# A flamingo block on eight cores: the high half of the transposed context as a packed bf16 tile of its own

## The diff under test

The float32 transposed context has one landing place instead of two. Its high half becomes a packed bf16 tile in two sets, as the low half already is; ScalarE writes it with a copy that rounds, one third of an entry at a time, at tiles 1, 2 and 3 of the seven (two tiles after the load of that third was issued); for the first entry GpSimd writes it. The load of a third waits until GpSimd's subtraction has read that third of the entry before. The score matmuls, the key and value matmuls behind the loop and GpSimd's subtraction read the packed tile. The two tiles together take as many bytes as the float32 tile took, so what lies behind them keeps its place.

```diff
--- before.py
+++ after.py
@@ -74,6 +74,7 @@
 MASK_AT, KEEP_AT, KEEP_ROWS_AT, SEARCH_AT = 0, 4, 12, 40
 
 LOWS = 3
+CT_HIGH = (1, 2, 3)
 CT_LOAD, CX_LOAD = (-1, 0, 1), (4, 5, 6)
 CT_LOW, CX_LOW = (-1, 0, 1), (3, 4, 5)
 W_AT, W1_EARLY = 70, (0, 1, 2, 3, 7)
@@ -141,7 +142,8 @@
         MN = sb("M_N_split", [P, 2, 2, H * C], BF16)
         Ms, Ns = MN[:, 0], MN[:, 1]
 
-        cT_mem = sb("context_T", [P, 2, NK])
+        cT_mem = sb("context_T", [P, NK])
+        cT_high = sb("context_T_high", [P, 2, NK], BF16)
         sb("pad_before_context_rows", [P, 8])
         cx_mem = sb("context_rows", [P, 2 * KC * T1 * VS // 2])
         cT_low = sb("context_T_low", [P, 2, NK], BF16)
@@ -301,7 +303,7 @@
 
         def cT_part(par, a, columns):
 
-            return cT_low[:, par, columns] if a else high(cT_mem[:, par, columns])
+            return cT_low[:, par, columns] if a else cT_high[:, par, columns]
 
         def cx_float(par):
             return cx_mem[:, KC * C * par:KC * C * (par + 1)]
@@ -355,7 +357,9 @@
 
         def load_cT(issuer, b, k):
             part = slice(LOW_T * k, LOW_T * (k + 1))
-            issuer.dma_start(cT_mem[:, b % 2, part], ctx_T[b][:, part]).then_inc(sem(f"ld_cT{b % 2}{k}"), 16)
+            if b:
+                issuer.wait_ge(sem("cT_lo"), LOWS * (b - 1) + k + 1)
+            issuer.dma_start(cT_mem[:, part], ctx_T[b][:, part]).then_inc(sem(f"ld_cT{k}"), 16)
 
         def load_cx(issuer, b, k):
             part = slice(LOW_X * k, LOW_X * (k + 1))
@@ -498,11 +502,14 @@
 
             def context_T_low(b, k):
 
-                pool.wait_ge(sem(f"ld_cT{b % 2}{k}"), 16 * (b // 2 + 1))
+                part = slice(LOW_T * k, LOW_T * (k + 1))
+                if b == 0:
+                    pool.wait_ge(sem(f"ld_cT{k}"), 16)
+                    pool.tensor_copy(cT_part(0, 0, part), cT_mem[:, part]).then_inc(sem("cT_hi"), 1)
+                pool.wait_ge(sem("cT_hi"), LOWS * b + k + 1)
                 if b > 1:
                     pool.wait_ge(sem("sc_mm"), BT * (b - 1))
-                part = slice(LOW_T * k, LOW_T * (k + 1))
-                pool.tensor_tensor(cT_part(b % 2, 1, part), cT_mem[:, b % 2, part], cT_part(b % 2, 0, part), ALU.subtract
+                pool.tensor_tensor(cT_part(b % 2, 1, part), cT_mem[:, part], cT_part(b % 2, 0, part), ALU.subtract
                                    ).then_inc(sem("cT_lo"), 1)
 
             def context_rows_low(b, k):
@@ -1100,6 +1107,14 @@
                     act.wait_ge(sem("padded"), 2 * RING)
                 act.activation(prob_rows[tau % RING][0][:, 0:NK], prob_f[tau % RING], ACT.Copy).then_inc(sem("p_hi"), 1)
 
+            def context_T_high(b, k):
+
+                act.wait_ge(sem(f"ld_cT{k}"), 16 * (b + 1))
+                if b > 1:
+                    act.wait_ge(sem("sc_mm"), BT * (b - 1))
+                part = slice(LOW_T * k, LOW_T * (k + 1))
+                act.activation(cT_part(b % 2, 0, part), cT_mem[:, part], ACT.Copy).then_inc(sem("cT_hi"), 1)
+
             def copy_mask(part):
 
                 b, j = part
@@ -1140,8 +1155,10 @@
                     probabilities_high(tau)
                     piece = low_piece(tau, CT_LOAD)
                     if piece and piece[0] > 1:
-                        act.wait_ge(sem("sc_mm"), BT * (piece[0] - 1))
                         load_cT(act, *piece)
+                    piece = low_piece(tau, CT_HIGH)
+                    if piece:
+                        context_T_high(*piece)
                     piece = low_piece(tau, CX_LOAD)
                     if piece and piece[0] > 1:
                         act.wait_ge(sem("pv_mm"), BT * (piece[0] - 1))
```

## The program it belongs to

```python
def _L0_xattn_ref(Q, K, V, Wq, bq, Wk, bk, Wv, bv, Wo, bo):   # 16 heads of 64; K = V = ctx_1024, 16 x 1500 x 128
    ...
    scores = jnp.einsum('bhqd,bhkd->bhqk', q, k) * scale
    attn = jax.nn.softmax(scores, axis=-1)
    out = jnp.einsum('bhqk,bhkd->bhqd', attn, v)
    ...
    return out @ Wo + bo
...
x = x + jnp.tanh(g_xattn[0]) * _L0_xattn_ref(_layernorm(x, axis=-1), ctx_1024, ctx_1024, ...)
x = x + jnp.tanh(g_ffn[0]) * _L0_ffn_ref(_layernorm(x, axis=-1), ...)
x = x + jnp.tanh(g_xattn[1]) * _L1_xattn_ref(_layernorm(x, axis=-1), ctx_1024, ctx_1024, mask_1x1xSxS2_ik0, ...)
x = x + jnp.tanh(g_ffn[1]) * _L1_ffn_ref(_layernorm(x, axis=-1), ...)
return x
```

## Where the time went without the edit

| | |
|---|---|
| time, median of 3 (lowest, highest) | 707.74 us (706.4, 710.42) |
| profiled execution: its own time, span of its slowest core | 708.01 us, 705.9 us |
| spans of the 8 cores | 692.0 to 705.9 us |
| busy of the span: TensorE, VectorE, ScalarE, GpSimd | 648.4, 455.9, 477.5, 506.4 us |
| TensorE busy, 160 to 220 us / granted clock | 59.01 of 60 us / 1.00 |
| TensorE busy, 220 to 280 us / granted clock | 59.23 of 60 us / 1.00 |
| TensorE busy, 280 to 340 us / granted clock | 59.89 of 60 us / 1.00 |
| TensorE busy, 340 to 400 us / granted clock | 52.69 of 60 us / 1.00 |
| TensorE busy, 560 to 640 us / granted clock | 65.58 of 80 us / 0.84 |

### Profiler output for the unedited kernel

How to read it: one execution, slowest core, us unless ns; L and a number is a source line. 1 busy time by engine, 2 the same in 40 slices (tenths; PEclk the granted TensorE clock), 3 DMA queues, 4 the chain that set the end, 5 groups by cost and what they waited for, 6 DMA issues and landing times.

```text
span 705.9 us, 16919 instructions; the slowest of 8 cores (692.0 to 705.9 us)
## 1 busy us (share of the span) xinstructions
PE 648.4 (92%) x6787; PEld 488.7 (69%) x6787; DVE 455.9 (65%) x893; ACT 477.5 (68%) x642; POOL 506.4 (72%) x336
## 2 busy tenths in 40 slices
PE   5899999899999999999997799999999778599977
PEld 4457776677677787786765577877776758477877
DVE  5777666466656656556787456555678658689843
ACT  3797777577777557757875577577678677545541
POOL 6589888788797788997896689699877232358700
PEclk9999999999999999999999999999999899679988
DMA  8689999999999999999999999999998943600000
GB/s 243 173 187 186 239 189 201 223 198 249 204 231 225 209 197 220 229 227 224 203 220 178 233 226 237 195 263 231 194 234 198 184 126 74 201 16 2 2 1 4
DMA packets 370349, 128.43 MB, mean 182 GB/s; under 512 B 354416, under 2 KB 360672, under 8 KB 369888
## 3 DMA queue, kind: packets, MB, share of 16 engines
q1 hardware_dynamic: 358176, 105.59, 80.6%
q10 hardware_dynamic: 12096, 21.77, 12.3%
HBM read 36.82 MB, written 0.11 MB: 52 GB/s over the span
## 4 chain that ended last, share of the span: by engine, by line
PE 53%; DMA 15%; DVE 11%; POOL 8%; issue 7%; ACT 4%; SPq 1%; ACTq 0%; POOLq 0%; DVEq 0%
PE ps L733 16%; PE ps L592 6%; PE ps L594 6%; PE ps L593 6%; DMA W<-W 4%; DMA W<-third_probabilities 4%; DVE tile_score_maxima L1426 3%; DMA W<-work 3%; PE ps L940 3%; DMA W<-x_rows 3%; POOL work L548 3%; PE ps L979 2%; POOL W L548 2%; POOL third_probabilities L548 2%; PE ps L918 2%
## 5 line engine op out<-in xcount | busy, mean ns | idle before, releaser
L1426 DVE TENSOR_REDUCE tile_score_maxima<-ps 128x1 f32<-128x1500 f32 x112 | 192.5, 1719 | 145.8 <-PE ps L594 145.8
L733 PE MATMUL ps<-context_rows,W 128*128 128x128 bf16 (+1 forms) x2688 | 254.7, 222 | 14.5 <-DMA W<-x_rows 7.4
L733 PEld LDWEIGHTS ps<-context_rows,W 128*128 128x128 bf16 (+1 forms) x2688 | 213.3, 97 | 23.6 <-issue 13.2
L733 PE MATMUL ps<-context_rows_low,W 128*128 128x128 bf16 x1344 | 167.9, 220 | 0.0
L1091 ACT ACTIVATE work<-ps,minus_maxima 128x1500 f32<-128x1500 f32 x75 | 113.3, 1510 | 67.5 <-DVE minus_maxima L1433 67.5
L548 POOL TENSOR_TENSOR third_probabilities<-third_probabilities 128x1500 bf16<-128x1500 f32 x37 | 112.4, 3037 | 36.4 <-ACT third_probabilities L1101 31.1
L548 POOL TENSOR_TENSOR work<-work 128x1500 bf16<-128x1500 f32 x38 | 116.2, 3057 | 31.0 <-ACT work L1101 21.9
L733 PEld LDWEIGHTS ps<-context_rows_low,W 128*128 128x128 bf16 x1344 | 131.6, 98 | 5.8 <-issue 1.4
L548 POOL TENSOR_TENSOR W<-work,x_rows 128x1500 bf16<-128x1500 f32 x37 | 112.7, 3046 | 26.0 <-ACT x_rows L1101 18.4
L592 PE MATMUL ps<-context_T,queries_outputs 128*128 128x500 bf16 x336 | 128.7, 383 | 1.8 <-DVE rcol L1486 1.6
L594 PE MATMUL ps<-context_T,queries_outputs 128*128 128x500 bf16 x336 | 128.5, 382 | 0.0
(11 more groups left out here) (286 smaller groups left out, 964.4 us busy)
## 6 DMA issues: line engine op xcount, KB each, us to landing
context_rows<-in_ctx_rows ACTq DMA_DIRECT2D x42, 256.0 KB, 5.0
context_T<-in_ctx_T ACTq DMA_DIRECT2D x42, 250.0 KB, 4.4
W<-in_W SPq DMA_DIRECT2D x3, 768.0 KB, 4.8
M_N_split<-in_V SPq DMA_DIRECT2D x1, 2048.0 KB, 7.7
context_rows<-in_ctx_rows SPq DMA_DIRECT2D x6, 256.0 KB, 8.4
context_T<-in_ctx_T SPq DMA_DIRECT2D x6, 250.0 KB, 7.5
queries_outputs<-M_N_split SPq DMA_DIRECT2D x32, 46.9 KB, 2.1
W<-in_W SPq DMA_DIRECT2D x5, 256.0 KB, 4.8
```

The source lines that it names most:

```text
L733: last = pe.matmul(outputs_of(tau), v[0:n, a, c, :], cx_part(b % 2, low, slice(C * c, C * (c + 1)))[0:n], start=a + c + low == 0, stop=a = ...
L1426: dve.tensor_reduce(m_raw[:, tau % 4:tau % 4 + 1], scores_of(tau), mybir.AxisListType.XY, ALU.max, negate=True).then_inc(sem("m_raw"), 1)
```

## Measured

Change in run time: +2.3%.

The changed kernel takes 723.3 us (719.98 to 730.12), against 709.08 us for the kernel before in the same comparison: 1.0226 times as long, 95% interval 1.0127 to 1.0324. It is slower, where the prediction had 703.7 us.

A forecast was written before the change was run, and what follows sets the result against it. The prediction took TensorE to bound the attention loop: 5 us saved by packed score matmuls, 1 us lost to late exponentials, so -4 us and 703.7 us. Range 698.5 to 710 us.

The forecast's parts named there:

- the forecast 6.7 us: Score matmuls on TensorE: 672 that read the high half, each about 10 ns shorter when packed, if TensorE paces every one.
- that TensorE sets the pace: Attention loop: TensorE, busy 59.01 to 59.89 of 60 us, sets the pace, so about three quarters of 6.7 us is gained.
- the term of the sum: Saving from packed score matmuls in the attention loop: 5 us, about three quarters of 6.7 us.
- The prediction's period of TensorE: Attention loop: TensorE takes some 4.2 us per tile, which ScalarE with an added copy might exceed.
- the 1 us charged: Loss in the loop from exponentials that ScalarE's added copies make late: 1 us.
- The idle time that they were to fit into: ScalarE's waits for the maxima, 22.6 us in 23 waits, to hide the 0.55 us copies in most tiles.
- The forecast's way to a slower kernel: Tiles with another ScalarE copy: probabilities late, 45 tiles lose 0.2 us each, saving 3 us, about 713 us; slower 0.11.

The follow-up runs named there:

- the last run: The changed kernel with landing place behind all other tiles and packed high halves at the start of their old places; 708.73 against 706.68 us for the kernel before, ratio 1.0018.

## Review

### Why the prediction was wrong

**The main cause.** The change made the kernel 2.3% slower because of where its two tiles, the float32 landing place and the packed high half, lie in SBUF. With the very same instructions, packed reads, 45 ScalarE copies of 0.60 us, one landing place and GpSimd's subtraction of 1.14 us, but with the landing place behind all other tiles and each set of packed high halves at the start of its half of the old float32 tile, the kernel took 1.0018 times the time before (0.9982 to 1.0053), where the change took 1.0226 (1.0127 to 1.0324). They were measured in different comparisons, each against the kernel before on the same chip. What the places act on is seen in SyncE's queue, which issues the transposes of the probabilities: the two transposes of a tile took 4.12 us there before, 4.48 us after the change, 4.22 us with the tiles moved, while each larger group of compute instructions kept its mean duration within 1% between the last two. That queue takes its instructions in order, so the transpose of a finished probability copy was issued 5.30 us after the copy instead of 3.91 (4.33 with the tiles moved). TensorE's stall, the time by which the starts of the output matmuls lie further apart than back to back, rose from 0.67 to 1.89 us per batch entry, 19.5 us in 16 entries. The matmuls' saving of 6.4 us comes off that, and 13.1 of the 14.6 us by which the loop got longer are explained. With the tiles moved the stall was 1.20 us. So of the 19.5 us, 8.5 us come without the change's places and use up the matmuls' saving, and 11.0 us come with the places; they are the loss. This split rests on one profiled execution of each kernel.

**What stays open.** Which of the two tiles must not lie where the change puts it, and why its place slows transposes that touch neither, no run shows. The changed kernel with every second entry landing behind all tiles had its transposes at 4.32 us and 1.0136 (1.0051 to 1.0222), so sparing half of the landings does not undo the loss. All five kernels that had the packed tile at the change's place, 6000 bytes behind the start of the old tile, had transposes of 4.32 to 4.52 us, and the six that had not, 4.02 to 4.22 us. On one and the same chip it was 4.32 against 4.02 and 4.08 us, on another 4.46 against 4.15 and 4.15 us. The landing place alone divides them less well, as the old place took half of the landings in the fast kernel before too. Nor are loads needed for the difference: one transpose with no load of the context in flight took 1.92 us in the mean after the change, 1.72 us in the kernel before and 1.72 us with the tiles moved (1.84 to 1.92 us in the five kernels, 1.69 to 1.75 us in the six). That speaks for the packed tile's place, which the compute engines alone write and read, and is no proof. Other addresses were not tried.

**Right: the size of the packing's effect on one matmul.** The prediction took 10 ns for each of 672 matmuls from durations of 383 and 372 ns. Their starts moved from 221.4 and 220.6 ns apart to 212.6 and 210.3 ns, 9.5 ns each, 6.4 us together, against the forecast 6.7 us. By the Trainium skill, TensorE: Matmul & The Clock Gate, section Back-to-back issue gap, a single warm matmul takes N / 2.4 + 2.5 ns, which makes an estimate of 210.8 ns for 500 columns; the packed starts agree with it, the strided ones lay 10 ns above. For a stream of matmuls with weight loads the same section has about 131 ns at 512 columns; the stream measured here stayed at 210 ns for 500, and the measurement decides.

**Wrong: that TensorE sets the pace, so that most of this is gained.** The prediction read busy shares of 59.0 to 59.9 us in 60 as a TensorE that nothing else holds up, and counted 5 us. But matmuls overlap: each lasts 0.37 us and starts 0.21 us after the one ahead, so small gaps between starts don't show as idle time. The transposes ran close behind: the kernel before already stalled for 0.67 us per entry. With the kernel before relieved of about 60 ns per tile in another way (two of each three score matmuls cut to 476 columns), over 6 us less work left the time at 1.0004 (0.9970 to 1.0039), and the stall was 0.90 us per entry. So even without the harm of the places the saving was worth little or nothing; the term of the sum should have been 0 to 2 us instead of 5. The prediction's period of TensorE, some 4.2 us per tile, was low too: from one exponential to the next it was 4.64 us in the mean of the cores.

**Right in size, small in effect: ScalarE's copies.** The prediction had 0.55 us for each and 1 us for what they delay. They took 0.60 us, and with the 45 copies alone, into a tile that nobody reads, the kernel before became 1.0036 times as long (1.0004 to 1.0068), 2 to 3 us, of which the interval leaves room for the 1 us charged. The idle time that they were to fit into, 22.6 us in 23 waits, was that of two probability buffers of three. Leaving 42 of the copies out of the changed kernel left it at 1.0157 (1.0051 to 1.0263).

**Left out of the sum: the places of the tiles, 11 us.** The forecast's way to a slower kernel was a ScalarE whose copies make probabilities late, 713 us (its own terms, 9 us lost and 3 saved, make 713.7). Probabilities and transposes did come late, but nearly as late without the copies: 5.28 us from copy to transpose against 5.30. GpSimd's subtraction, which the prediction left out, went from 1.02 to 1.14 us; put back to 1.02 us it left the changed kernel at 1.0164 (1.0036 to 1.0292). The description of the change says that what lies behind the two tiles keeps its place. The tiles' own new places and the time of the transposes had no term in the prediction, and there the loss was.

**Two theories that fell on the way.** That TensorE's quicker pace disturbs the transposes: with one more matmul of 128 columns per tile the changed kernel was as slow, 1.0200 (1.0119 to 1.0280), with 4.46 us for two transposes. That packed access as such makes the loss: packed at the moved places the time was 1.0018. A small effect of it isn't ruled out, for strided at these places two transposes took 4.02 us and packed 4.22 us, on different chips. By the Trainium skill, SBUF — State Buffer, section Who interferes with whom, a DMA never contends with a compute engine. The runs don't settle whether that holds here: the last run has all the engines' accesses of the change without its loss, yet the transposes took longer with a tile at one address that only compute engines write and read.

### What to carry to other kernels

Before a busy share near 100% is taken as room for a gain, look at what runs second: here the queue of transposes left so little slack that 6 us less TensorE work gave no gain that could be measured. Look at how long the queue's instructions last and at who waits for whom on it, in both traces and on all cores; a wait that changes sides (24.7 us of the queue for TensorE in the mean of eight cores, then 7.3 us) tells more than the busy times. And when a change also moves a tile, build the same change with the tile elsewhere before blaming an engine: the addresses of two tiles were worth 2% here, more than the work that the change took away from TensorE (6.4 us).

### What the runs showed of the hardware

- A bf16 operand read with a step of two elements costs TensorE about 10 ns per 500 columns: 220.6 to 221.4 ns between starts against 210.0 to 212.6 ns packed, at full granted clock.
- The places of two tiles that the transposes don't touch went with their time on the queue: 4.48 against 4.22 us for two of 128 x 1536 bf16, same instructions, one profiled execution of eight cores each. The cause isn't known.
- GpSimd's subtraction of 128 x 500 took 1.02 us with both inputs in one float32 tile (the bf16 one with a stride), 1.14 us with the bf16 input packed in a tile of its own, and 1.25 us with it strided in a tile of its own.
- ScalarE's copy of 128 x 500 took 0.60 us, from float32 and from strided bf16 alike (603 and 604 ns), and 0.76 us when it wrote its bf16 output with a step of two elements.
